# Attention output computed transposed, probabilities normalised and x split on GpSimd

### What is the reference?

```python
def attn_layer(x, Wqkv, qs, ksc, Wo):
    b, n, _ = x.shape
    qkv = x @ Wqkv
    q, k, v = jnp.split(qkv, 3, -1)
    q, k, v = (sh(q), sh(k), sh(v))            # heads apart
    q = l2norm(q) * qs
    k = l2norm(k) * ksc
    q = q * cos * scale + rotate_half(q) * sin * scale
    k = k * cos * inv + rotate_half(k) * sin * inv
    out = local_attention(q, k, v)             # softmax(q k^T * 8 + mask) v, by windows
    out = out.transpose(0, 2, 1, 3).reshape(b, n, INNER)
    return out @ Wo

for i in range(DEPTH):
    x = attn_layer(shift_tokens(x), Wqkv[i], q_scale[i], k_scale[i], Wo[i]) + x
    x = ffn_layer(shift_tokens(x), ln_g[i], ln_b[i], W1[i], b1[i], W2[i], b2[i]) + x
```

### What does the change do?

The probabilities are divided by their sums on POOL, before they are turned, and no longer as a product of DVE on the output; DVE keeps the reciprocal, one step earlier. The applied product is made with the values stationary and the turned probabilities moving, so that the output comes out transposed: its transposes on PE (turn_output) fall away, and ACT copies px to oT at the end of its step. To fill both halves of the partitions, the par of a head alternates its half with the pair c, and the host reverses the halves of every other pair of wo. The projected output goes to pt instead of px. The scores of all eight pairs are made in one go, the probabilities are turned after the first projections, and ACT's copy pT comes after the first exponents. POOL makes x_hi (a copy of ACT before) and x_lo.

```diff
@@ -423,19 +427,31 @@
             def split_x(slot, t, l, pos):
                 at = slice(slot * P, (slot + 1) * P)
+                pool.tensor_copy(x_hi[:, at], xs_all[:, bass.ds(pos, P)]).then_inc(xt_ready, 1)
                 pool.wait_ge(xt_ready, t + l + 1)
+                apart(pool)
                 pool.tensor_tensor(x_lo[:, at], xs_all[:, bass.ds(pos, P)], x_hi[:, at].bitcast(F32), ALU.subtract)\
                     .then_inc(x_split, 1)
             def attention_step(part, j, t0, l, b, h):
                 t = t0 + j
-                if live(part, j)[0]:
+                has = live(part, j)
+                if has[0]:
                     for c in range(QC):
                         r = rt[:, j % 2, c, :]
                         pool.wait_ge(u_read, t * QC + c + 1)
                         pool.tensor_tensor(r, r, tmp[:, c, :], ALU.add).then_inc(rope_done, 1)
+                    if has[1]:
+                        pool.wait_ge(vu_done, t * 2)
+                        apart(pool)
                     split_x(1 - j % 2, t + 1, l, next_tile(j, b))
+                if has[2]:
+                    p = pr[:, j % 2, :, :, :].rearrange("p c a s -> p (c a) s")
+                    pool.wait_ge(inv_done, t - 1)
+                    pool.tensor_tensor(p, p, rs[:, j % 2, :, :].rearrange("p c a -> p (c a)").unsqueeze(2).to_broadcast([P, HEADS, SLOTS]),
+                                       ALU.mult).then_inc(pn_done, 1)
+                if has[0]:
                     pool.wait_ge(newton, (t + 1) * NEWTON)
                     for c in range(QC):
                         r = heads8(rt[:, j % 2, c, :])
...
@@ -481,6 +497,8 @@
                         .then_inc(tab_ready, 1)
             def meet(l, n):
+                pool.wait_ge(x_ready, l * 2 * B + 2 * B + 2)
+                apart(pool)
                 split_x(0, l * TPL + TPL, l + 1, 0)
                 tables(l + 1)
                 attention_step("first", 0, l * TPL + TPL, l + 1, 0, 0)
...
@@ -630,55 +649,52 @@
                 if cs[0] == 2:
                     pe.wait_ge(qk_evac, t * 2 + 1)
                 elif part != "first":
-                    pe.wait_ge(ot_evac, t - 2)
+                    pe.wait_ge(resid_done, t * 2 - 4)
                 pe.wait_ge(norm_done, t * QC + cs[-1] + 1)
                 apart(pe)
                 transpose_halves(pt, lambda i, rows: rt[rows, j % 2, cs[0] + i // 4, i % 4 * P:(i % 4 + 1) * P], tr_done)
             def turn_probabilities(j, t, part):
-                pe.wait_ge(exp_done, t * 2 + 2)
+                pe.wait_ge(pn_done, t + 1)
                 if part != "first":
-                    pe.wait_ge(on_done, t)
+                    pe.wait_ge(ot_evac, t)
                 apart(pe)
                 transpose_halves(px, lambda i, rows: pr[rows, j % 2, i, :, :].rearrange("p a s -> p (a s)"), pt_done)
-            def apply(j, t, pair, after_output, heads):
+            def apply(j, t, pair, heads):
                 if heads[0] == 0:
+                    pe.wait_ge(vs_done[j % 2], copied(pair))
                     pe.wait_ge(pt_evac, t + 1)
-                    if after_output:
-                        pe.wait_ge(resid_done, t * 2)
-                    pe.wait_ge(vs_done[j % 2], copied(pair))
-                    apart(pe)
-                for c in heads:
+                else:
+                    pe.wait_ge(pv_half, t + 1)
+                apart(pe)
+                for c2 in heads[::2]:
                     for i in range(WPT):
-                        for par in range(2):
-                            row = HALF * par
-                            if i == 1 + 2 * par:
-                                values = v[row:row + SLOTS, j % 2, par, :]
-                            else:
-                                values = (vw0, vwx, vw2, vwx)[i][row:row + SLOTS, j % 2, :]
-                            mm = nc.tensor.matmul(px[w * i:w * i + w, par, c * DH:(c + 1) * DH],
-                                                  pT[row:row + SLOTS, c, w * i:w * i + w],
-                                                  values[:, c * DH:(c + 1) * DH], start=True, stop=True)
-                if heads[-1] == PAIRS - 1:
-                    mm.then_inc(pv_done, 1)
-
-            def turn_output(t, after_turn):
+                        for c1 in (c2, c2 + 1):
+                            for par in range(2):
+                                c = (c1 + par * PAIRS // 2) % PAIRS
+                                row, to = HALF * par, side(c, par)
+                                if i == 1 + 2 * par:
+                                    values = v[row:row + SLOTS, j % 2, par, :]
+                                else:
+                                    values = (vw0, vwx, vw2, vwx)[i][row:row + SLOTS, j % 2, :]
+                                at = c % 4 * P + w * i
+                                mm = nc.tensor.matmul(px[to:to + DH, c // 4, at:at + w],
+                                                      values[:, c * DH:(c + 1) * DH],
+                                                      pT[row:row + SLOTS, c, w * i:w * i + w], start=True, stop=True)
+                mm.then_inc(pv_half if heads[0] == 0 else pv_done, 1)
+
+            def project_output(j, t, after_turn):
+
+                pe.wait_ge(ot_evac, t + 1)
                 if after_turn:
                     pe.wait_ge(qk_evac, (t + 2) * 2 + 2)
-                pe.wait_ge(on_done, t + 1)
+                else:
+                    pe.wait_ge(resid_done, t * 2)
                 apart(pe)
-                transpose_halves(pt, lambda i, rows: o[rows, i // 4, i % 4 * 2:i % 4 * 2 + 2, :].rearrange("p a d -> p (a d)"),
-                                 ot_done)
-
-            def project_output(j, t, after_turn):
-
-                pe.wait_ge(ot_evac, t + 1)
-                if after_turn:
-                    pe.wait_ge(pt_evac, t + 2)
                 for c in range(PAIRS):
-                    mm = nc.tensor.matmul(px[:, 0, 0:P], wo_s[:, c, :], oT[:, j % 2, c, :],
+                    mm = nc.tensor.matmul(pt[:, 0, 0:P], wo_s[:, c, :], oT[:, j % 2, c, :],
                                           start=(c == 0), stop=(c == PAIRS - 1))
                 mm.then_inc(wo_done, 1)
...
@@ -688,20 +704,16 @@
                 at = [(j - d) % NT for d in range(5)]
                 start = h if part == "loop" and j == 0 else int(part != "loop" and at[2] == 0)
                 pair = l * (TPL // 2) + b * 2 + h + (j - 3) // 2
+                early = part == "first" and j == 1
                 if has[2]:
-                    score(at[2], t - 2, part, start, LOW)
-                if has[4]:
-                    turn_output(t - 4, has[2])
-                if has[3]:
-                    turn_probabilities(at[3], t - 3, part)
-                if has[2]:
-                    score(at[2], t - 2, part, start, HIGH)
+                    score(at[2], t - 2, part, start, range(PAIRS))
                 if has[0]:
                     pe.wait_ge(x_split, t + l + 1)
                     project(j, t, part, (0, 1))
                 if has[4]:
-                    project_output(at[4], t - 4, has[3])
-                early = part == "first" and j == 1
+                    project_output(at[4], t - 4, has[2])
+                if has[3]:
+                    turn_probabilities(at[3], t - 3, part)
                 if early:
                     project(j, t, part, (2, 3))
                     pe.wait_ge(x_ready, l * 2 * B + 2 * B)
...
@@ -710,11 +722,11 @@
                 if has[0] and not early:
                     project(j, t, part, (2, 3))
                 if has[3]:
-                    apply(at[3], t - 3, pair, has[4], LOW)
+                    apply(at[3], t - 3, pair, LOW)
                 if has[1]:
                     turn(at[1], t - 1, part, (2, 3))
                 if has[3]:
-                    apply(at[3], t - 3, pair, has[4], HIGH)
+                    apply(at[3], t - 3, pair, HIGH)
                 if has[1]:
                     project_values(at[1], t - 1, has[0])
                 if part == "drain" and j == 0:
...
@@ -870,18 +878,14 @@
                 t = t0 + j
                 has = live(part, j)
                 at = [(j - d) % NT for d in range(5)]
-                if has[4]:
-                    act.wait_ge(ot_done, t - 3)
-                    act.activation(oT[:, at[4] % 2, :, :].rearrange("p i (a t) -> p i a t", t=HALF), halves_of(pt), ACT.Copy)\
-                        .then_inc(ot_evac, 1)
+                if has[0]:
+                    square(j, t, part, (0, 1))
+                if has[2]:
+                    exponents(at[2], t - 2, 0)
                 if has[3]:
                     act.wait_ge(pt_done, t - 2)
                     act.activation(pT[:, :, :].rearrange("p i (a t) -> p i a t", t=HALF), halves_of(px), ACT.Copy)\
                         .then_inc(pt_evac, 1)
-                if has[0]:
-                    square(j, t, part, (0, 1))
```

(63 more changed lines are left out.)

### Where does the old version spend its time?

The page is one execution under the profiler, slowest core; times in us unless marked ns, Lnnn a source line. Parts: engine busy times, 40 slices in busy tenths (PEclk is TensorE's granted clock), DMA queues, the critical chain, the costliest instruction groups (busy, mean ns, idle before and its releaser), DMA issues. The chain is left out here.

```text
span 3400.6 us, 173512 instructions
## 1 busy us (share of the span) xinstructions
PE 3093.2 (91%) x70608; PEld 2351.1 (69%) x70608; DVE 2746.3 (81%) x5562; ACT 2513.6 (74%) x8465; POOL 2168.7 (64%) x2156
## 2 busy tenths in 40 slices
PE   6699998989999889999889999898999988999986
PEld 4477776667777657777657777656777765777763
DVE  4589996689998479999478999668999847999946
ACT  3488887378888358888548888737888836888842
POOL 1477775667776467777466777467777656777643
PEclk9799999999999999999899999999999999999987
DMA  2022221022222112222102222102222211222200
GB/s 69 10 58 63 57 60 52 27 56 64 56 60 61 37 38 65 56 60 60 56 17 62 60 57 63 48 27 64 56 62 58 58 35 46 56 62 58 59 26 25
DMA packets 109804, 175.40 MB, mean 52 GB/s; under 512 B 26160, under 2 KB 32432, under 8 KB 108848
## 3 DMA queue, kind: packets, MB, share of 16 engines
q1 hardware_dynamic: 109616, 172.88, 18.7%
HBM read 19.69 MB, written 2.10 MB: 6 GB/s over the span
## 5 line engine op out<-in xcount | busy, mean ns | idle before, releaser
L437 POOL TENSOR_TENSOR rt<-rt,tmp 128x512 f32<-128x512 f32 x768 | 971.5, 1286 | 181.4 <-DVE tmp L1035 181.3
L443 POOL TENSOR_TENSOR rt<-rt,rn 128x512 f32<-128x512 f32 x768 | 777.1, 1043 | 342.0 <-DVE rn L1065 309.5
L858 ACT ACTIVATE pr<-ps,mx 128x64 f32<-128x64 f32 x3072 | 927.5, 371 | 4.7 <-DVE mx L1071 4.3
L858 ACT ACTIVATION_READ_ACCUMULATOR pr<-ps,mx 128x1 f32 x3072 | 795.0, 266 | 0.0
L1034 DVE TENSOR_TENSOR rt<-pu,tab 128x512 f32<-128x512 f32 x768 | 526.5, 686 | 108.6 <-ACT sq L849 89.9
L600 PE MATMUL pu<-w_hi,x_lo 128*128 128x512 f32 x1152 | 534.6, 464 | 55.2 <-DVE tmp L1035 33.8
L849 ACT ACTIVATE sq<-pu 128x512 f32<-128x512 f32 x768 | 448.7, 626 | 162.3 <-PE pu L602 143.5
L1035 DVE TENSOR_TENSOR tmp<-pu,tab 128x512 f32<-128x512 f32 x768 | 522.4, 680 | 0.0
L1042 DVE TENSOR_REDUCE ss<-sq 128x16 f32<-128x1024 f32 x384 | 465.8, 1213 | 5.2
L602 PE MATMUL pu<-w_hi,x_hi 128*128 128x512 f32 x1152 | 466.1, 405 | 0.2 <-issue 0.2
L601 PE MATMUL pu<-w_lo,x_hi 128*128 128x512 f32 x1152 | 462.8, 402 | 0.0
(11 more groups left out here) (150 smaller groups left out, 5893.8 us busy)
## 6 DMA issues: line engine op xcount, KB each, us to landing
vw<-v SPq DMA_DIRECT2D x768, 64.0 KB, 2.0
vw<-v SPq DMA_DIRECT2D x384, 128.0 KB, 2.4
vwx<-v SPq DMA_DIRECT2D x384, 128.0 KB, 2.4
w_in<-wqkv SPq DMA_DIRECT2D x6, 1536.0 KB, 6.1
wo_s<-wo SPq DMA_DIRECT2D x6, 512.0 KB, 7.0
out<-x SPq DMA_DIRECT2D x8, 256.0 KB, 2.3
w_s<-w SPq DMA_DIRECT2D x6, 341.0 KB, 3.1
w_s<-w SPq DMA_DIRECT2D x6, 192.0 KB, 2.9
```

The source lines that it names most:

```text
L437: pool.tensor_tensor(r, r, tmp[:, c, :], ALU.add).then_inc(rope_done, 1)
L443: pool.tensor_tensor(r, r, per_head(rn[:, j % 2, c, :]), ALU.mult).then_inc(norm_done, 1)
L858: e = act.activation(pr[:, j % 2, c, par, :], ps[:, par, c * SLOTS:(c + 1) * SLOTS], ACT.Exp, bias=mx[:, j % 2, par, c:c + 1], accum_out=r ...
```

### What were the times without the change?

| what | value |
|---|---|
| time, median of three | 3398.45 us |
| profiled execution: its time, its span | 3402.39 us, 3400.6 us |
| busy PE, DVE, ACT, POOL | 91%, 81%, 74%, 64% |
| granted TensorE clock, mean | 0.966 |
| one step, DVE: product o<-px,rs; reciprocal rs | 1.22 us; 0.24 us |
| one step, PEld: transposes pt<-idn,o | 0.57 us |
| one step, ACT: copy x_hi; copy pT, to the next start | 0.33 us; 0.92 us |
| one step, POOL: rope adds; x_lo; scaling by rn | 5.05 us; 0.41 us; 4.05 us |

### What did the forecast say?

A loop through ACT and PE was taken to set the 13.2 us step; 3.4 plus 9.6 us made 13.0, saving 0.2 over 192 steps, some 40 us, part taken off for PE's round: 3367 us, range 3335 to 3430.

### Faster or slower?

The changed kernel is slower: 3654.23 us (median of four runs, 3602.44 to 3676.73) against 3400.11 us before. Its runs scatter by 2%, those of the kernel before by 0.4%, and the scatter goes with the mean granted TensorE clock: 0.939, 0.930, 0.913 and 0.911, from the shortest run to the longest. The profiled execution is the one of 3676.43 us with 0.913, so its rows show more of the low clock than the 3617 us hold.

A forecast was written before the change was run, and what follows sets the result against it.

The forecast's parts named there:

- The failed step: POOL in attention steps: 9.5 us plus a product of about 2.0 and a copy near 0.4 make 12 us, under the 13.2 us period.
- The sum by the loop of ACT and PE: Attention step: PE and handover 3.4 us plus ACT's part 9.6 us give 13.0 us, 0.2 less than before.
- that tie: PE's own round, where the residual add holds back the turn of keys, ties with the loop at about 12.9 us.
- One term of the sum: PE's three terms up to ACT's first square, put at 1.0 us of the 3.4 us between copy and squares.
- The strongest rival that was named: Applied products, 64 value columns loaded: each half 0.25 us longer, PE's round 13.4 us, time 3435 us; slower overall 0.23.
- Layer joints and the feed-forward stage should stay as they are: Outside the attention steps: no change in time expected, the whole gain coming from the 192 steps.

### Why was the prediction wrong?

The forecast was 3367 us, 1% faster, in a range of 3335 to 3430 us. The change measured 3654 us as the median of its four runs; the two of them that are compared here took 3617 us on average, 6.3% slower (1.059 to 1.067).

**The main cause.** POOL's new product over the probabilities (1.9 us a step) runs while DVE works through its nine small operations for the inverse norms, and a small DVE operation that meets it stands still until it ends: 1.83 us instead of 0.19. With one wait added, so that POOL begins the product behind the small operations, the changed kernel took 3364.5 us, 253 us less than without and 1.1% less than the kernel before. The same product put into the kernel before, on data that nobody uses, took that one from 3403 to 3603 us.

The Trainium skill (SBUF — State Buffer, section "Who interferes with whom") says that DVE and GpSimd share a pair of SBUF ports as an exclusive lock, and that a DVE instruction with two SBUF inputs blocks against a GpSimd instruction that reads SBUF. The traces agree: the operation held for 1.83 us was a tensor_tensor of two SBUF tiles, and the halt ended with POOL's product. Where the kernel before was given a memset on POOL in place of the product, ten such operations that began within the memset took 0.19 us. The same section has tensor_scalar contend when in a 2-port mode; here tensor_scalar operations on 32 columns were held for 1.83 us by the product and for 2.30 us by x_lo and a memset.

**The failed step** is the one on POOL: "nearly full, but under the period". The busy time was right, 9.5 + 1.9 and the copy of 0.3 against 13.2 us, and the price of the product too (2.0 forecast, 1.9 measured). But the sum treated POOL and DVE as engines that only meet at semaphores. What counts is what DVE does during those 1.9 us, and the sum put that at nothing: each small operation that met the product came 1.64 us late (1.83 - 0.19). A trace of the kernel before hinted at it: the tensor_scalar of DVE that ran beside x_lo took 0.43 us in the median, against 0.25 us in the changed kernel, where x_lo comes later.

With five products of no use put into that wait the mean clock went from between 0.911 and 0.939 in the changed kernel's four runs to 0.969 and the time to 3562 us. So of the 253 us about 200 are the halt at full clock (3562 - 3364) and 40 to 70 the clock. The split is rough. The filler also takes 1.25 us of PE in each step, of which most lay in time that was idle. And the two costs aren't independent: at the full clock 179 products held a small operation, in the changed kernel's profile only 112, as behind a stretch at the low clock POOL, which waits up to 4.5 us for PE, starts so late that the small operations are already through.

**The sum by the loop of ACT and PE** (a step of 13.0 us, 0.2 less, set by ACT's copy of qT, the scores and projections behind it, and the next squares) didn't hold for the change either. With only the wait added, the steps took 13.35 us on average, against 13.32 before. That this kernel's 3364.5 us lie next to the forecast of 3367 is luck: what it gained came at the joints of the layers, which the forecast had left as they were. What PE waits for had changed, too: before, for the copy of qT ahead of the scores (0.3 us); now not for that, but up to 0.8 us ahead of the turn of keys, for the residual add or for POOL's scaling of the keys by their inverse norms. The forecast had named that tie and priced PE's round at about 12.9 us. Steps near the forecast, 13.16 us, came only with the applied products back in their old orientation as well, where the kernel took 3333.7 us and its output comes in another order, so it is no version of the change. One term of the sum, 1.0 us for the three products ahead of the first square, isn't in the rows that it names. It is right by the trace of the kernel before: there the weights of the first product start at 1005.24 and the square at 1006.24.

**The strongest rival that was named,** products with 64 stationary columns that cost 0.25 us more a half, had its size right and its price wrong. (A half is one half of a step's products of probabilities and values.) From the last projection to the turn of queries it is 1.38 us instead of 1.12, and from there to the projection of the values 1.71 instead of 1.43, about 0.27 us more each. But with these products and no halt the steps took 13.35 us, as before the change (13.32), not 13.4 and more, and the kernel was 1.1% faster, where 3435 us had been forecast. Going back to the old orientation, with the new order of the loops kept, gave 31 us.

**"Layer joints and the feed-forward stage should stay as they are"** missed as well, to the good side. The five stretches from the last x_lo of a layer's loop to the first of the next took 548 us before and 512 us with the wait in place, 7.3 us less each, which is nearly all that kernel gained. In the first of them, 5.8 us shorter, the second of the feed-forward's reciprocal roots on POOL starts 35.8 instead of 40.6 us behind the last x_lo, so most of it is won by then, while the attention drains. That it comes from the shorter way of the last tiles (no division on DVE, no transposes of the output) fits, but wasn't tried by itself.

### What carries over to other kernels?

Before work goes to GpSimd, look at what VectorE runs in those microseconds, not only at how much room GpSimd has: here short VectorE operations with two SBUF inputs, and tensor_scalar on SBUF, were held until a GpSimd instruction had ended. If such a chain is there, order the long GpSimd instruction behind it with a wait; here one wait was worth some 250 us. And a wait of PE can cost twice, by itself and by the clock that falls behind it: here waits of some 2 us did.

### What did the runs show of the hardware that was not expected?

- The halt has the length of the other engine's instruction, not of the work: 32 columns of DVE waited 1.83 us behind 1024 columns of POOL, and up to 2.3 us behind the two POOL instructions x_lo and memset in a row.
- A POOL memset, which reads nothing, holds a tensor_scalar of DVE as the product does (1.87 us, 21 times); the kernel before took 3639 us with it. It doesn't hold a tensor_tensor or scalar_tensor_tensor of DVE with two SBUF inputs, which the product does hold: ten of them that began within the memset took 0.19 us.
- Once the clock comes in, the loop falls into a pattern of four steps (13.2, 18.0, 14.0, 16.2 us). The kernel's own runs then differ by 2%, where all others here stay within 0.5%. That the pattern's place against the clock differs from run to run would explain it, but wasn't tested.
